# ScalarE's copy of the turned attention output moves between its two copies of the turned rows

## The chip, the core and the metric

The kernel runs on one core of a Trainium2 chip. The metric is the device time of one execution, in microseconds, as the median of several runs. TensorE (PE in the profile, its weight loads PEld), VectorE (DVE), ScalarE (ACT), GpSimd (POOL) and the DMA queue of SyncE (SP) each run their own stream of instructions in order, and meet only through semaphores.

## What is computed

64 images and 64 texts of 77 tokens become rows of 192 numbers: 1 class token, 196 image patches and 77 text tokens, together 274 rows per sample. A text encoder of two layers makes the text rows. Then one attention block and one mixture of 16 experts run over all rows. The part that matters here is the attention block, cut short:

```python
h = concatenate([tok(x), txt(x_txt)], axis=1)          # 64 x 274 x 192
n = layernorm(h)
q, k, v = elu(n @ Wq) + 1, elu(n @ Wk) + 1, n @ Wv      # 4 heads of 64
S, z = running sums over the first axis of k v^T and k  # linear attention
out = (q S) / max(q . z, 1e-6)
h = h + (out @ Wo) * sigmoid(n @ Wg)
h = h + moe(layernorm(h))                               # 16 experts, capacity 64 per sample
```

## The kernel before

Three phases follow each other: `text_phase`, `fusion_phase` and `moe_phase`. The change lies in `fusion_phase`. It is written out as 68 turns, and each turn handles several samples at different stages. In turn i the stage `a` loads and normalises sample i, `b1` makes queries, keys and values of sample i-1, `b2` finishes the attention of sample i-2, `c` does the second normalisation and the router of sample i-3, and `d` counts the slots of sample i-4. The order of the work on each engine is the order in which its `turn` function is written; nothing reorders it. The 274 rows of a sample are cut in three pieces (99, 98 and 77 rows). The width of 192 is cut into a low part (128) and a high part (64).

The end of a turn is where the change lies. Its steps on each engine are these.

- TensorE waits for `ln1` and turns the normalised rows `ln` (L944 for the low part into bank 5, L945 for the high part into bank 6), then counts up `xT_turned`. It waits for `o_ready` and turns the attention output `o` (L1119, six transposes: three for half k=0 into bank 1, with `oT_turned`, then three for half k=1 into bank 2, with `oT_turned_high`). It turns the keys (L970, `kt_turned`). Then it multiplies the turned output by `wo` (L1135, six products that the profile shows as twelve loads and twelve matmuls): k=0 for the pieces n=0, 1 and 2, then k=1 for the same. The pieces n=0 and 1 are written into bank 5, the piece n=2 into bank 6. The last of them counts up `y_done`. The next turn begins with the products of queries and keys (L995, L1000).
- ScalarE copies the turned high part of `ln` twice from bank 6, once to partitions 0 to 63 (L922) and once to partitions 64 to 127 (L923, which counts up `xT_hi`). Then it waits for `oT_turned` and copies half k=0 of the turned output from bank 1 (L926, `oT_ready`), the turned keys (L929, `kt_ready`), the exponentials of the router (L932), and in the next turn the text rows (L881, L882).
- VectorE copies the low part (L1274, `xT_lo`) and half k=1 of the output (L1277, `oT_high`), works on the router (L1282 to L1295, the last with `rp_ready`), then waits for `y_done`, gates the result (L1299 and L1301) and adds it to `h` (L1304). The second normalisation starts on that (L1189, L1194, L1197 with `var2`).
- GpSimd, after the table scatter (L855, three indirect DMAs), waits for `rp_ready`, scales three pieces (L864), adds (L867), takes a power for the second normalisation (L827 to L836, `rms_ready`), and later one for the first normalisation of the next sample (L841 to L845, `rstd1`). On `rstd1` ScalarE makes `ln` (L918, `ln1`), and so the circle closes.

Since bank 5 and bank 6 hold the turned rows until they are copied out, the products of L1135 wait for `xT_lo` and `xT_hi` besides `oT_ready`.

Of the kernel before, what the change touches and what calls it, by code (L numbers as in the profile page):

```python
# [11 lines left out]
ACT = mybir.ActivationFunctionType  # L12
# [6 lines left out]
SEQ = 1 + IMG + TXT  # L19
D = 192  # L20
D0, D1 = 128, 64
# [620 lines left out]
def fusion_phase(nc, io, out, txt, txt_aff, ident, image_dram, rows_dram, table_dram, run, wo_low, wo_high, expert_i, offs_i, sems):  # L642


    with ExitStack() as ctx:
# [226 lines left out]
        @block.scalar  # L872
        def _(act):
            act.wait_ge(made, MADE)

            def turn(i, p4, a, b1, b2, c, d):
                p2 = p4 % 2
                if a:
                    if i >= 1:
                        act.wait_ge(tx_turned, i)  # L880
                    act.activation(tx[:, 0, :], txt[:, 0, i * TXT:(i + 1) * TXT], ACT.Identity, scale=txt_aff[:, 0, 0:1], bias=txt_aff[:, 1, 0:1])  # L881
                    act.activation(tx[0:D1, 1, :], txt[0:D1, 1, i * TXT:(i + 1) * TXT], ACT.Identity,  # L882
                                   scale=txt_aff[0:D1, 0, 1:2], bias=txt_aff[0:D1, 1, 1:2]).then_inc(tx_made, 1)
                if b1:
                    q = 1 - p2
                    for n in range(4):
                        act.wait_ge(qk_done, 4 * (i - 1) + n + 1)
                        act.wait_ge(fm, 4 * (i - 1) + n + 1)
                        act.activation(e_sb[:, n, :], B[3 + n][:, 0:SEQ], ACT.Exp)  # L889
                        act.activation(r_sb[:, n, :], B[3 + n][:, 0:SEQ], ACT.Relu).then_inc(qk_read, 1)  # L890
                if a:
                    act.wait_ge(tx_turned, i + 1)
                    if i >= 4:
                        act.wait_ge(l_ready, i - 3)
                        act.wait_ge(base_ready, i - 3)
                    act.activation(h[0:TXT, p4, 2, :], B[1][0:TXT, 0:D], ACT.Copy).then_inc(text_ready, 1)
                if b2:
                    act.wait_ge(st_done, i - 1)
                    act.activation(st[:], B[0][:, 0:4 * (AD + 1)].rearrange("p (g n e) -> p g n e", g=2, n=2), ACT.Copy).then_inc(st_ready, 1)
                if b1:  # L900
                    act.wait_ge(vg_done, 4 * (i - 1) + 1)
                    act.activation(va[0:CH, q, 0:2, :, 0:AD], B[3][0:CH, :].rearrange("p (c h e) -> p c h e", c=2, h=AH), ACT.Copy).then_inc(vg_ready, 1)
                    act.wait_ge(vg_done, 4 * (i - 1) + 2)
                    act.activation(va[0:CH, q, 2, :, 0:AD], B[4][0:CH, 0:DIM].rearrange("p (h e) -> p h e", h=AH), ACT.Copy).then_inc(vg_ready, 1)
                    act.wait_ge(vg_done, 4 * (i - 1) + 3)
                    act.activation(th[:, q, 0:2, :], B[5][0:CH, 0:2 * D].rearrange("p (c n) -> p c n", c=2), ACT.Tanh, scale=0.5).then_inc(vg_ready, 1)
                    act.wait_ge(vg_done, 4 * (i - 1) + 4)
                    act.activation(th[:, q, 2, :], B[6][0:CH, 0:D], ACT.Tanh, scale=0.5).then_inc(vg_ready, 1)
                if c:
                    act.wait_ge(nT_turned, i - 2)  # L910
                    act.activation(nT[:, 0, 0:SEQ], B[1][:, 0:SEQ], ACT.Copy)
                    act.activation(nT[0:D1, 1, 0:SEQ], B[2][0:D1, 0:SEQ], ACT.Copy).then_inc(nT_ready, 1)
                if a:
                    act.wait_ge(rstd1, i + 1)
                    if i >= 1:
                        act.wait_ge(xT_turned, i)
                    for n in range(NC_):
                        mm = act.activation(ln[:, n, :], h[:, p4, n, :], ACT.Identity, scale=rs1[:, n:n + 1], bias=nb1[:, n:n + 1])  # L918
                    mm.then_inc(ln1, 1)
                if a:  # L920
                    act.wait_ge(xT_turned, i + 1)
                    act.activation(xT[0:D1, p2, 1, 0:SEQ], B[6][0:D1, 0:SEQ], ACT.Copy)  # L922
                    act.activation(xT[D1:128, p2, 1, 0:SEQ], B[6][0:D1, 0:SEQ], ACT.Copy).then_inc(xT_hi, 1)  # L923
                if b2:
                    act.wait_ge(oT_turned, i - 1)
                    act.activation(oT[:, 0, 0:SEQ], B[1][:, 0:SEQ], ACT.Copy).then_inc(oT_ready, 1)  # L926
                if b1:
                    act.wait_ge(kt_turned, i)
                    act.activation(kt[:], B[0][0:CH, :].rearrange("p (c n) -> p c n", c=2), ACT.Copy).then_inc(kt_ready, 1)  # L929
                if c:  # L930
                    act.wait_ge(ex_in, i - 2)
                    act.activation(ex[:], less[:], ACT.Exp).then_inc(ex_ready, 1)  # L932
            turns(act, turn)

        @block.tensor
        def _(pe):
# [138 lines left out]
            def turn(i, p4, a, b1, b2, c, d):  # L1075
                p2 = p4 % 2
                q2 = 1 - p2
                if b1:
                    queries_keys(i - 1, q2, attended=b2, finished=c)
                if d:  # L1080
                    counts(i - 4)
                if a:
                    pe.wait_ge(tx_made, i + 1)
                    pe.transpose(B[1][0:TXT, 0:D0], tx[:, 0, :], ident[:])
                    pe.transpose(B[1][0:TXT, D0:D], tx[0:D1, 1, :], ident[0:D1, 0:D1]).then_inc(tx_turned, 1)
                if b2:
                    if c and not b1:
                        pe.wait_ge(y_read, i - 2)
                    attend(i - 2, p2, projected=b1)
                    states(i - 2, p2)  # L1090
                if b1:
                    values_gate(i - 1, q2, attended=b2)
                if c:
                    pe.wait_ge(normed, i - 2)
                    if a:
                        pe.wait_ge(text_ready, i + 1)
                    turned(rt[:, q2, :, :], B[1], B[2]).then_inc(nT_turned, 1)
                if b2:
                    numerators(i - 2, p2, projected=b1)
                if c:  # L1100
                    pe.wait_ge(nT_ready, i - 2)
                    pe.wait_ge(slots_ready, i - 2)
                    for n in range(NC_):
                        for k in range(2):
                            mm = pe.matmul(B[7][0:CH, n * RW:(n + 1) * RW], nT[:, k, C_OFF[n]:C_OFF[n] + CH], wr[:, k, :],
                                           start=(k == 0), stop=(k == 1))
                    mm.then_inc(lg_done, 1)
                if a:
                    pe.wait_ge(ln1, i + 1)
                    if b1:  # L1110
                        pe.wait_ge(vg_ready, 4 * i)
                    turned(ln, B[5], B[6]).then_inc(xT_turned, 1)
                if b2:
                    if a and not c:
                        pe.wait_ge(text_ready, i + 1)
                    pe.wait_ge(o_ready, i - 1)
                    for k in range(2):
                        for n in range(NC_):
                            mm = pe.transpose(B[1 + k][:, C_OFF[n]:C_OFF[n] + C_LEN[n]],  # L1119
                                              o[0:C_LEN[n], 2 * n + k, :, :].rearrange("p h e -> p (h e)"),  # L1120
                                              ident[0:C_LEN[n], 0:C_LEN[n]])
                        mm.then_inc((oT_turned, oT_turned_high)[k], 1)
                if b1:
                    keys_turned(i - 1, q2)
                if b2:
                    pe.wait_ge(oT_ready, i - 1)
                    if a:
                        pe.wait_ge(xT_lo, i + 1)
                        pe.wait_ge(xT_hi, i + 1)
                    for k in range(2):  # L1130
                        if k == 1:
                            pe.wait_ge(oT_high, i - 1)
                        for n in range(NC_):
                            bank, col = (B[5], n * D) if n < 2 else (B[6], 0)
                            mm = pe.matmul(bank[0:CH, col:col + D], oT[:, k, C_OFF[n]:C_OFF[n] + CH], wo[:, k, :],  # L1135
                                           start=(k == 0 and col == 0), stop=(k == 1), skip_group_check=True)
                    mm.then_inc(y_done, 1)
# [541 lines left out]
```

## Time and profile before

| | |
|---|---|
| median of 3 runs | 2771.67 us |
| lowest to highest | 2770.77 to 2775.4 us |
| the profiled execution's own time | 2768.78 us |
| its span from the first to the last instruction | 2767.0 us |
| mean granted TensorE clock | 0.98 of full speed |
| TensorE busy | 2638.3 us, 95% of the span |
| VectorE, GpSimd, ScalarE busy | 61%, 51%, 38% |

The profile is of one execution, 1.8 us of which lie outside the span. The fusion turns run from about 830 to 1990 us after the span's start, the expert phase from about 2060 us on. The share of busy time is a first look only. What a step is worth is read from the stretch in which it runs, and there from the idle time before an instruction and what ended it.

### The profile page before, as it was taken

The numbers are of one execution on the slowest core, as the hardware profiler recorded it, in microseconds if no ns is written. First come the engines' busy times: TensorE is split into PE (matmuls) and PEld (weight loads), VectorE is DVE, ScalarE is ACT, GpSimd is POOL, SyncE is SP. The second block draws the span as 40 slices with busy tenths as digits, with TensorE's granted clock in tenths as the row PEclk, the third lists the DMA queues.
The fourth block names the chain that finished last, engine by engine and source line by source line (L and its number), as shares of the span: only waits on it lengthen the run. The fifth ranks groups of instructions, "written<-read, shape, count | busy, mean of one in ns | idle before, by whom it ended". The sixth has DMA issues, their size and how long they took to land. (4 is left out here: it accounts for less than half of the span.)

```text
span 2767.0 us, 83322 instructions
## 1 busy us (share of the span) xinstructions
PE 2638.3 (95%) x31036; PEld 2288.3 (83%) x31036; DVE 1686.4 (61%) x4771; ACT 1045.7 (38%) x2855; POOL 1407.8 (51%) x2075
## 2 busy tenths in 40 slices
PE   8999999999959999999999999999949999999998
PEld 8988885788638888888888888888749999999998
DVE  2108996799647877787778778778733333333332
ACT  1116664566434444444444544444301111111111
POOL 4404441344204676667667666766644444444443
PEclk9999999999979999999999999999959999999999
DMA  8970000000010111121121111111125555555563
GB/s 257 262 216 1 0 0 29 4 0 0 7 38 27 56 43 53 56 64 49 52 64 55 50 56 56 39 52 47 49 79 194 196 193 190 194 200 195 193 191 101
DMA packets 152495, 249.63 MB, mean 90 GB/s; under 512 B 47659, under 2 KB 112184, under 8 KB 152242
## 3 DMA queue, kind: packets, MB, share of 16 engines
q1 hardware_dynamic: 90530, 101.62, 12.8%
q10 hardware_dynamic: 35360, 99.89, 10.8%
q0 software_dynamic: 26352, 44.60, 4.7%
q8 instruction: 176, 2.88, 0.5%
q14 instruction: 77, 0.63, 0.1%
HBM read 185.06 MB, written 65.69 MB: 91 GB/s over the span
## 5 line engine op out<-in xcount | busy, mean ns | idle before, releaser
L1410 POOL DMA_INDIRECT out<-m_ob,m_ids x153 | 158.5, 1036 | 342.2 <-DVE m_ob L1545 337.1
L1533 DVE TENSOR_SCALAR m_hidT<-m_u 128x384 f32<-128x384 f32 x153 | 85.3, 557 | 277.0 <-PE m_u L1495 277.0
L1443 ACT ACTIVATE m_hidT<-m_u 128x384 f32<-128x384 f32 x153 | 75.1, 491 | 473.4 <-PE m_u L1495 473.4
L1489 PE MATMUL m_u<-m_xa,m_wi 128*128 128x128 f32 x1836 | 231.2, 276 | 1.3 <-ACT m_xa L1447 1.3
L1489 PEld LDWEIGHTS m_u<-m_xa,m_wi 128*128 128x128 f32 x1836 | 225.9, 193 | 2.2 <-issue 2.2
L855 POOL DMA_INDIRECT expert_table<-f_tid_i,f_slot x192 | 193.4, 1008 | 58.5 <-issue 53.3
L841 POOL TENSOR_TENSOR f_rs<-f_ve,f_minus_half 99x3 f32<-99x3 f32 x64 | 55.3, 864 | 282.7 <-DVE f_ve L1240 282.7
L1020 PE MATMUL f_quad<-f_wv,f_xT 128*99 128x256 f32 (+1 forms) x768 | 196.8, 391 | 0.0
L571 DVE TENSOR_REDUCE t_top<-t_scores 77x12 f32<-77x924 f32 x128 | 140.6, 1098 | 85.5 <-PE t_scores L440 85.5
L1545 DVE SCALAR_TENSOR_TENSOR m_ob<-m_y,m_rows 128x192 f32<-128x192 f32 x153 | 63.9, 418 | 197.1 <-PE m_y L1507 197.1
L864 POOL TENSOR_SCALAR f_ob<-f_rt 99x192 f32<-99x192 f32 x192 | 173.5, 914 | 18.0 <-DVE f_rt L1295 15.1
L1402 POOL DMA_INDIRECT m_rows<-token_rows,m_ids x153 | 154.9, 1013 | 53.9 <-issue 49.7
L1507 PE MATMUL m_y<-g_wo_low,m_hidT 128*128 x918 | 174.9, 327 | 0.7 <-DVE m_ob L1545 0.7
L1507 PE MATMUL m_y<-g_txt,m_hidT 128*128 x918 | 174.3, 326 | 0.0
L889 ACT ACTIVATE f_e<-f_quad 128x274 f32<-128x274 f32 x256 | 107.9, 421 | 161.9 <-PE f_quad L1000 161.8
L1507 PEld LDWEIGHTS m_y<-g_txt,m_hidT 128*128 128x128 f32 x918 | 153.5, 190 | 0.0
L1135 PE MATMUL f_quad<-f_wo,f_oT 128*99 128x192 f32 x768 | 142.3, 336 | 10.1 <-ACT f_oT L926 10.1
L1058 PE MATMUL f_quad<-f_va,f_at 128*99 128x65 f32 x1536 | 150.0, 255 | 0.0
L1020 PE MATMUL f_quad<-f_wg,f_xT 128*99 128x192 f32 (+1 forms) x768 | 146.6, 331 | 0.0
L1507 PEld LDWEIGHTS m_y<-g_wo_low,m_hidT 128*128 128x128 f32 x918 | 145.7, 191 | 1.1 <-issue 1.0
L1020 PEld LDWEIGHTS f_quad<-f_wv,f_xT 128*99 128x99 f32 (+1 forms) x768 | 116.1, 164 | 35.7 <-issue 15.9
L573 DVE TENSOR_TENSOR t_lowered<-t_scores,t_top 77x924 f32<-77x924 f32 x128 | 142.9, 1117 | 4.4
(278 smaller groups left out, 6983.1 us busy)
## 6 DMA issues: line engine op xcount, KB each, us to landing
m_wi<-in_wi ACTq DMA_DIRECT2D x153, 576.0 KB
t_patches<-in_patches SPq DMA_DIRECT2D x49, 768.0 KB, 5.2
token_rows<-f_rt SPq DMA_DIRECT2D x64, 150.0 KB
token_rows<-f_rt SPq DMA_DIRECT2D x64, 148.5 KB
image_rows<-t_image ACTq DMA_DIRECT2D x49, 192.0 KB, 5.2
f_image<-image_rows SPq DMA_DIRECT2D x128, 73.5 KB
token_rows<-f_rt SPq DMA_DIRECT2D x64, 116.7 KB
out<-f_ob SPq DMA_DIRECT2D x64, 74.2 KB
```

Of the source, the lines that this page charges most:

```text
L571: dve.tensor_reduce(out=top[:, par, :, :], in_=s, axis=AX.X, op=ALU.max).then_inc(topped, 1)
L573: dve.tensor_tensor(lowered[:, par, :, :, :], s, top[:, par, :, :].unsqueeze(3).to_broadcast(wide), ALU.subtract).then_inc(lower_done, 1)
L855: pool.indirect_dma_start(out=table_dram, out_offset=bass.IndirectOffsetOnAxis(ap=slot[rows, p2, n:n + 1], axis=0), in_=tid_i[rows, p2, n: ...
L864: mm = pool.tensor_scalar(ob[:, q, n, :], rt[:, q, n, 0:D], rt[:, q, n, 2 * D:2 * D + 1], None, ALU.mult)
L889: act.activation(e_sb[:, n, :], B[3 + n][:, 0:SEQ], ACT.Exp)
L1020: return pe.matmul(B[3 + bank][0:CH, col:col + width], xT[rows, p2, level, C_OFF[cc]:C_OFF[cc] + CH], w[rows, level, :], start=start, stop ...
L1058: mm = pe.matmul(to(n, g, r), at[:, 2 * g + r, C_OFF[n]:C_OFF[n] + CH], va[:, p2, n, 2 * g + r, :], start=False, stop=True, skip_group_che ...
L1135: mm = pe.matmul(bank[0:CH, col:col + D], oT[:, k, C_OFF[n]:C_OFF[n] + CH], wo[:, k, :], start=(k == 0 and col == 0), stop=(k == 1), skip_ ...
L1402: pool.indirect_dma_start(out=g[:, p, :], out_offset=None, in_=rows_dram, in_offset=bass.IndirectOffsetOnAxis(ap=idt[:, p:p + 1], axis=0), ...
L1410: pool.indirect_dma_start(out=out.rearrange("b t n -> (b t) n"), out_offset=bass.IndirectOffsetOnAxis(ap=idt[:, p:p + 1], axis=0), in_=ob[ ...
L1489: pe.matmul(ps_u[f // HC][:, c * TILE:(c + 1) * TILE], wi[:, w, f * 128:(f + 1) * 128], xa[:], start=(c == 0), stop=False, skip_group_chec ...
L1507: mm = pe.matmul(ps_y[:, 0:D], hidT[:, par, f, :], wo[:, ds(e, 1), f % HC, :].rearrange("p e n -> p (e n)"), start=(f == 0), stop=(f == FC ...
```

## The change

ScalarE's copy of half k=0 of the turned attention output (L926), with its wait for `oT_turned`, is moved ahead of the second copy of the turned high part (L923). TensorE no longer waits for `xT_hi` ahead of all of its `wo` products, but ahead of the first of them that writes bank 6 (k=0, n=2).

```diff
@@ ScalarE's turn
                 if a:
                     act.wait_ge(xT_turned, i + 1)
                     act.activation(xT[0:D1, p2, 1, 0:SEQ], B[6][0:D1, 0:SEQ], ACT.Copy)
-                    act.activation(xT[D1:128, p2, 1, 0:SEQ], B[6][0:D1, 0:SEQ], ACT.Copy).then_inc(xT_hi, 1)
                 if b2:
                     act.wait_ge(oT_turned, i - 1)
                     act.activation(oT[:, 0, 0:SEQ], B[1][:, 0:SEQ], ACT.Copy).then_inc(oT_ready, 1)
+                if a:
+                    act.activation(xT[D1:128, p2, 1, 0:SEQ], B[6][0:D1, 0:SEQ], ACT.Copy).then_inc(xT_hi, 1)
@@ TensorE's turn
                     pe.wait_ge(oT_ready, i - 1)
                     if a:
                         pe.wait_ge(xT_lo, i + 1)
-                        pe.wait_ge(xT_hi, i + 1)
                     for k in range(2):
                         if k == 1:
                             pe.wait_ge(oT_high, i - 1)
                         for n in range(NC_):
+                            if k == 0 and n == 2 and a:
+                                pe.wait_ge(xT_hi, i + 1)
                             bank, col = (B[5], n * D) if n < 2 else (B[6], 0)
```

## Rows read from the trace of the kernel before

**Rows 1.** The page: busy time, share of the span and instructions of each engine.
```profile
PE 2638.3 (95%) x31036; PEld 2288.3 (83%) x31036; DVE 1686.4 (61%) x4771; ACT 1045.7 (38%) x2855; POOL 1407.8 (51%) x2075
```
**Rows 2.** Busy time by stretch: stretch, length, then each engine, PEclk, DMA share, GB/s.
```profile
880.00:1400.00 520.00, 515.51 (x5182) 434.11 (x5181) 413.08 (x1485) 253.16 (x730) 359.14 (x449) 1.00 0.19 54
1400.00:1990.00 590.00, 583.57 (x5867) 490.91 (x5866) 467.72 (x1678) 284.80 (x821) 405.27 (x507) 1.00 0.18 51
```
**Rows 3.** Waits, 830 to 1990 us: waiter, waited for, us in total, times, longest.
```profile
PEld f_quad L1135 <- ACT f_oT L926: 23.0, 61, 0.6
...
PEld f_bank L1119 <- DVE f_o L1270: 9.7, 58, 0.2
```
**Rows 4.** One turn in order of time, ScalarE: start, us, engine, line, what.
```profile
1472.11 0.39 ACT L922 ACTIVATE f_xT<-f_quad 64x274 f32<-64x274 f32 x1 [0.95 <-PE f_quad L945]
1472.52 0.39 ACT L923 ACTIVATE f_xT<-f_quad 64x274 f32<-64x274 f32 x1
1472.93 0.40 ACT L926 ACTIVATE f_oT<-f_bank 128x274 f32<-128x274 f32 x1
1473.26 0.60 ACT L929 ACTIVATE f_kt<-f_bank 99x512 f32<-99x512 f32 x1
1473.75 0.23 ACT L932 ACTIVATE f_ex<-f_less 99x48 f32<-99x48 f32 x1
```
**Rows 5.** The same turn, TensorE: first three transposes of L1119, then the last five.
```profile
1472.06 0.46 PE L1119 MATMUL f_bank<-g_ident,f_o 99*128 99x99 f32 x3
...
1472.20 0.56 PE L1119 MATMUL f_bank<-g_ident,f_o 98*128 98x98 f32 x5
1472.60 0.62 PE L970 MATMUL f_bank<-g_ident,f_qk 128*99 128x128 f32 x4
```
**Rows 6.** The same turn, TensorE's weight loads.
```profile
1472.53 0.47 PEld L970 LDWEIGHTS f_bank<-g_ident,f_qk 128*99 128x99 f32 x4
1473.38 1.88 PEld L1135 LDWEIGHTS f_quad<-f_wo,f_oT 128*99 128x99 f32 x12 [0.38 <-ACT f_oT L926]
```
**Rows 7.** The same turn, VectorE.
```profile
1472.11 0.44 DVE L1274 COPY f_xT<-f_quad 128x274 f32<-128x274 f32 x1
1472.80 0.44 DVE L1277 COPY f_oT<-f_bank 128x274 f32<-128x274 f32 x1 [0.24 <-PE f_bank L1119]
...
1474.36 0.20 DVE L1293 TENSOR_REDUCE f_esum<-f_ex 99x3 f32<-99x48 f32 x1
1474.59 0.18 DVE L1295 RECIPROCAL f_rt<-f_esum 99x3 f32<-99x3 f32 x1
1475.61 0.55 DVE L1299 SCALAR_TENSOR_TENSOR f_gated<-f_th,f_quad 99x384 f32<-99x384 f32 x1 [0.85 <-PE f_quad L1135]
...
1476.47 0.79 DVE L1304 SCALAR_TENSOR_TENSOR f_h<-f_gated,f_h 99x576 f32<-99x576 f32 x1
```
**Rows 8.** The same turn, GpSimd, up to the power of the next sample.
```profile
1473.95 0.96 POOL L855 DMA_INDIRECT expert_table<-f_tid_i,f_slot  x1 [0.30 <-issue]
1474.97 2.83 POOL L864 TENSOR_SCALAR f_ob<-f_rt 99x192 f32<-99x192 f32 x3
1477.89 1.40 POOL L867 TENSOR_TENSOR f_ob<-f_ob,f_rt 99x576 f32<-99x576 f32 x1
1479.38 1.38 POOL L827 TENSOR_TENSOR f_rs<-f_ve,f_minus_half 99x3 f32<-99x3 f32 x1
...
1486.89 0.86 POOL L841 TENSOR_TENSOR f_rs<-f_ve,f_minus_half 99x3 f32<-99x3 f32 x1 [4.01 <-DVE f_ve L1240]
```
**Rows 9.** The same turn, L864's second piece alone.
```profile
1475.73 0.76 POOL L864 TENSOR_SCALAR f_ob<-f_rt 99x192 f32<-99x192 f32 x1
```
**Rows 10.** The same turn, L864's third piece alone.
```profile
1476.47 1.33 POOL L864 TENSOR_SCALAR f_ob<-f_rt 99x192 f32<-99x192 f32 x1
```
**Rows 11.** A turn two earlier, VectorE's addition to h.
```profile
1439.33 1.05 DVE L1304 SCALAR_TENSOR_TENSOR f_h<-f_gated,f_h 99x576 f32<-99x576 f32 x1
```
**Rows 12.** That earlier turn, L864's third piece.
```profile
1439.36 0.75 POOL L864 TENSOR_SCALAR f_ob<-f_rt 99x192 f32<-99x192 f32 x1
```
**Rows 13.** The next turn, ScalarE makes the normalised rows.
```profile
1488.33 1.43 ACT L918 ACTIVATE f_ln<-f_h,f_nb,f_rs 99x192 f32<-99x192 f32 x3 [1.37 <-POOL f_nb L845]
```
**Rows 14.** The next turn, TensorE's first load of the normalised rows.
```profile
1489.91 0.17 PEld L944 LDWEIGHTS f_quad<-g_ident,f_ln 99*128 99x128 f32 x1
```
**Rows 15.** The next turn, ScalarE's copy of the output.
```profile
1491.50 0.40 ACT L926 ACTIVATE f_oT<-f_bank 128x274 f32<-128x274 f32 x1
```

## Prediction

> **What bounds the kernel now.** I read the page first: TensorE is busy for 95% of the span, the others for 61% at most [rows 1]. The stretches then say where its idle time lies. In the fusion turns it is busy for 515.5 of 520 us and for 583.6 of 590 us, at the full granted clock [rows 2]. So the turn is set by TensorE's own queue, and only what stops or feeds that queue counts. The table of waits names what stops it: before the loads of L1135 the queue stands idle for 23.0 us in 61 turns, each time for ScalarE's copy L926, and before L1119 for 9.7 us in 58 turns, for VectorE [rows 3]. Last I read single turns in order of time. The copies L926 of two turns are 18.57 us apart (1472.93 and 1491.50) [rows 4, 15]. That is the turn to shorten.
>
> Matmul busy time hides part of this idle time, because matmul records overlap; the loads' idle time, 0.38 us in the turn that I read [rows 6], is the better measure, and I check it below against what ScalarE can do.
>
> **What the change removes.** In this turn ScalarE runs L922, L923 and L926 end to end, starting at 1472.11, 1472.52 and 1472.93 [rows 4]. The loads of L1135 start at 1473.38, 0.05 after L926 has ended at 1473.33 [rows 4, 6]. Without L923 ahead of it, ScalarE would be free for L926 at 1472.52, where L923 starts now. The copy also needs the first three transposes of L1119. They end at 1472.52 [rows 5]. A release takes about 0.04: the last five transposes of L1119 end at 1472.76, and VectorE's copy L1277, which waits for them, starts at 1472.80 [rows 5, 7]. So L926 can start at 1472.56, 0.37 earlier, and the loads of L1135 at 1473.01. TensorE's queue is ready by then: the last load of L970 ends at 1473.00 [rows 6]. The end of the twelve loads, and `y_done` with it, moves by 0.37.
>
> Gain on TensorE's path: 61 turns x 0.37 = 22.6 us (62 turns hold both copies; in the first of them L926 waits for the transposes and not for L923).
>
> **What it adds.** On TensorE one wait, for `xT_hi`, now stands ahead of the third product. Behind it are queued the other three products and the next turn's L995; VectorE's L1299 waits for the last product. L923 starts after L926 at the distance of back-to-back copies, 0.41, so at 1472.97 at the latest, ends at 1473.36, and is seen by TensorE at 1473.41. The third product is the fifth of twelve loads that take 1.88 together, 0.16 apart, so its load is due at 1473.01 + 4 x 0.16 = 1473.65. The wait is over 0.24 before that: cost nothing; if L923 came 0.3 later, it would cost 0.06. The trace has a wait of the same kind in the same place, for `oT_high` ahead of the fourth product, and the twelve loads run without a gap across it [rows 6], so a satisfied wait costs nothing visible. `oT_high` itself is there when L1277 ends at 1473.24 [rows 7], and is due at 1473.01 + 6 x 0.16 = 1473.97. `xT_lo` is there at 1472.55 [rows 7].
>
> On ScalarE the wait for `oT_turned` now has L923 behind it as well as L929, L932 and the text copies. L923 is needed at 1473.65, above. L929 starts at 1473.26 now, and after the change at 1472.97 + 0.41 = 1473.38 at the latest. L932 then starts at most 0.12 later, at 1473.87, and ends at 1474.10; VectorE's L1293, which needs it, starts at 1474.36 [rows 4, 7]. So both are covered, L932 by 0.2 us. No queue of DMAs is crossed.
>
> **What is late next.** Three circles could hold the turn at its old length.
>
> The first is through VectorE and GpSimd: `y_done`, L1299, L1304, the second normalisation, L827 to L836, VectorE again, L841, L918, `ln1`, the transposes, L1135. It holds the segment that is shortened, so it gets 0.37 shorter too. Between L918's end at 1489.76 and the first load of L944 at 1489.91 lies 0.15 [rows 13, 14], of which 0.05 is the release: play of 0.10.
>
> The second is GpSimd alone, and it looks full: L864 starts at 1474.97, 0.06 after the third scatter of L855 has ended at 1474.91 [rows 8], and from there to L841 it has only waits of which VectorE's work is the other end. But one of its steps stretches. Pieces of L864 take 0.76; the third one takes 1.33 [rows 9, 10]. It overlaps VectorE's L1304, which runs from 1476.47 to 1477.26, and it ends 0.54 after that one [rows 7, 10]. Two turns earlier the two started in another order within 0.03 us: there L864's third piece took 0.75, and L1304 took 1.05 in place of 0.79 [rows 7, 11, 12]. So one of the two holds the other up, and here the end of L864 is set by the end of L1304, hence by `y_done`. L867 starts 0.09 after it and L827 0.09 after L867 [rows 8, 10]. If `y_done` comes 0.37 earlier, this part of GpSimd's turn comes 0.37 earlier, until L864's own beginning holds it: unhindered, the third piece would end at 1476.47 + 0.75 = 1477.22, against 1477.80 now. That play of 0.58 less 0.37 leaves 0.21. So GpSimd's circle gives way, with 0.21 to spare.
>
> The third begins at VectorE's L1295, which does not move against the transposes. It ends at 1474.77 and releases L864 [rows 7, 8]; that is the same start of L864, with the same 0.21 to spare. VectorE is then free for L1299 at 1474.77, and `y_done` would call it at about 1475.24.
>
> All three allow the full 0.37. **The sum:** 2768.78 - 22.6 = 2746.2 us for the profiled execution. It lies 2.9 us under the median of the runs, so for a median I take 2771.67 - 22.6 = 2749.1, rounded to 2749 us. The expert phase only starts earlier.
>
> A row that speaks against this is the meeting of L864 and L1304. With the change L1304 meets L864's second piece instead of its third: 1475.73 + 0.37 = 1476.10 against 1476.47 in time counted from `y_done`, so L1304 starts 0.37 after that piece. In the earlier turn L1304, 0.03 ahead of a piece, lost 0.26 (1.05 - 0.79); whatever holds it up lets go about 0.3 after the piece has started [rows 11, 12]. By that it is just free at 0.37. The Trainium skill (SBUF — State Buffer, Who interferes with whom) says otherwise: a VectorE instruction with two SBUF inputs and a GpSimd instruction that reads SBUF exclude each other, and the first keeps the pair for the whole instruction. By that sentence alone L1304 would wait for the whole 0.76; the 0.26 of the row speaks against so long a hold.
>
> **The rivals.**
>
> A, the forecast: 2749, and 2744 to 2757 with the runs' own spread and up to 0.1 us per turn lost again at the new meetings. Chance 0.72.
>
> B, the wait moves to L944, because L864's second piece holds L1304 for its whole length. L1304 then starts at 1476.86 and not at 1476.47, 0.39 late, and so do L867, L827, L841 and `ln1`. The play at L944 (0.10) and that of L926 behind L922 (0.04) take 0.14 of it; 0.25 of the 0.37 is lost. Gain 61 x 0.12 = 7 us: 2764. If GpSimd does not give way at all, only the 0.06 ahead of L864 is won: 61 x 0.06 = 4 us, 2768. For it: GpSimd's turn looks full. Against: rows 10 to 12. Chance 0.12.
>
> C, the edit does not do what it says, because L926 is not released by the first three transposes. If it came only with all six, it would start at 1472.80, 0.13 earlier than now: 61 x 0.13 = 8 us, 2764. If ScalarE's second copy then held up the third product for all that was won, it would be 2772. For it: the ends of matmuls are modelled. Against: the 0.04 after the last transposes. Chance 0.10.
>
> D, slower: L864's pieces land later than I put them, and L1304 arrives right after the second one has started and waits for all of it. It then loses up to 0.76, less the play of 0.14, less the 0.37 won: 0.25 longer per turn, 15 us, 2787. It decides for slower once L1304 loses over 0.51, that is if it arrives within the first 0.25 us of that piece and the piece holds on to its end; I put it at 0.37. Chance 0.06.
>
> **How the numbers follow.** The likeliest is A, 2749 us. About 0.2%, 5.5 us, is what a measurement of this kernel can tell from no change. A is faster by more; of B and C about half, 0.11, is faster by more than that and the rest about the same: faster 0.83, same 0.11, slower 0.06. The range of A holds 0.72; to leave out no more than 2 in 10 it is taken up to 2764, where the nearer ends of B and C lie: 2744 to 2764.
>
> **What would show each step.** Right: L926 starts some 0.37 ahead of where L923 left it, with its wait ended by L1119; L923 after it; the idle time before L1135's loads falls from 23.0 us to under 3; no wait of L1135 for L923; the turn takes about 18.20 us; L864's third piece still ends about 0.54 after L1304. Wrong, by B: a wait of L944 for L918 in most turns, and L1304 over 1 us long. By C: idle time before L1135 stays, or moves to its fifth load. By D: L944 waits over 0.4 us a turn.

## The result, and the profile after

The kernel with the change takes 2766.58 us (median of 17 runs, 2761.86 to 2770.42) against 2773.25 us for the kernel before on the same chips (17 runs). The ratio is 0.9977, with an interval of 0.997 to 0.9985. That is a gain of 6.7 us where 22.6 us was forecast, and the time lies above the forecast's range of 2744 to 2764 us.

The wait that was to go is gone. In the waits of the kernel after, from 830 to 1990 us (waiter, waited for, us in total, times, longest), the row of L1135, now L1137, which stood for 23.0 us [rows 3], is no longer there. A new one has come in its place: the loads of the normalised rows wait for ScalarE's L918.

```profile
ACT f_ln L918 <- POOL f_nb L845: 112.8, 61, 2.8
...
PEld f_quad L945 <- ACT f_ln L918: 18.4, 41, 0.5
PE f_quad L945 <- ACT f_ln L918: 12.8, 41, 0.4
```

It waits in 41 turns of 62, which says that there are two kinds of turn. The stretches of the kernel after show the two (stretch, length, then busy time of TensorE, its loads, VectorE, ScalarE, GpSimd, then clock, DMA share and GB/s):

```profile
880.00:1180.00 300.00, 300.00 (x3044) 255.32 (x3043) 244.46 (x872) 151.14 (x433) 208.88 (x264) 1.00 0.18 51
1200.00:1590.00 390.00, 383.41 (x3877) 325.41 (x3877) 321.94 (x1113) 188.51 (x545) 271.90 (x334) 1.00 0.19 56
```

In the first 300 us TensorE is busy all the time; from 1200 us on it stands idle for 6.6 us in 390. The granted clock is 1.00 in both. Turn by turn, from each of ScalarE's copies of the output to the next, the lengths are as follows (the first turn and the last two, which are partly filled, left out):

| kernel | lengths of the turns, us |
|---|---|
| before | 18.56 to 18.57; single ones of 18.61 (near 1176 us), 20.12 (near 1600 us) and 18.71 (near 1900 us) |
| after | 17 turns of 18.19 to 18.20, one of 18.27, then 18.59 to 18.66; single ones of 18.97 (near 1284 us), 18.22 and 20.25 (near 1590 and 1600 us) and 18.94 (near 1900 us) |

So for the first 17 turns the forecast of 18.20 us held to the hundredth. Then, at about 1190 us, the turns become 0.40 us longer, longer than before the change, and stay so.

A fast turn of the kernel after, in order of time, first ScalarE, then TensorE's loads. They answer to [rows 4] and [rows 6]; the moved copy is now L925, the second copy of the high part L927.

```profile
1026.51 0.39 ACT L922 ACTIVATE f_xT<-f_quad 64x274 f32<-64x274 f32 x1 [0.89 <-PE f_quad L946]
1026.95 0.40 ACT L925 ACTIVATE f_oT<-f_bank 128x274 f32<-128x274 f32 x1
1027.37 0.39 ACT L927 ACTIVATE f_xT<-f_quad 64x274 f32<-64x274 f32 x1
```

```profile
1026.93 0.47 PEld L971 LDWEIGHTS f_bank<-g_ident,f_qk 128*99 128x99 f32 x4
1027.40 1.71 PEld L1137 LDWEIGHTS f_quad<-f_wo,f_oT 128*99 128x99 f32 x11
```

The loads of the products follow those of the keys without idle time (1026.93 + 0.47 = 1027.40), and the wait for the second copy in their midst leaves no gap.

What differs between the two kinds of turn is how GpSimd's multiplies meet VectorE's addition to `h`, now L1306. First the fast turn: VectorE's addition, L864's second piece alone, then its third (each from the turn in order of time). They answer to [rows 7, 9, 10].

```profile
1030.48 0.76 DVE L1306 SCALAR_TENSOR_TENSOR f_h<-f_gated,f_h 99x576 f32<-99x576 f32 x1
...
1030.16 0.76 POOL L864 TENSOR_SCALAR f_ob<-f_rt 99x192 f32<-99x192 f32 x1
...
1030.90 0.97 POOL L864 TENSOR_SCALAR f_ob<-f_rt 99x192 f32<-99x192 f32 x1
```

Then a slow turn of the same kernel, in the same order, with L867 and VectorE's L1199 behind them.

```profile
1399.36 0.76 DVE L1306 SCALAR_TENSOR_TENSOR f_h<-f_gated,f_h 99x576 f32<-99x576 f32 x1
1401.53 1.38 DVE L1199 TENSOR_TENSOR f_ve<-f_mv,f_eps 99x3 f32<-99x3 f32 x1
...
1399.30 1.36 POOL L864 TENSOR_SCALAR f_ob<-f_rt 99x192 f32<-99x192 f32 x1
...
1400.65 0.75 POOL L864 TENSOR_SCALAR f_ob<-f_rt 99x192 f32<-99x192 f32 x1
1401.49 1.40 POOL L867 TENSOR_TENSOR f_ob<-f_ob,f_rt 99x576 f32<-99x576 f32 x1
```

In the fast turn the second piece starts 0.32 ahead of the addition and is not held up; the third waits for the end of the addition and loses 0.2. In the slow turn the second piece starts only 0.06 ahead, and it is the one that loses: 1.36 in place of 0.76. The third follows after it, so that L867 ends 4.38 us after L1301 has started (1402.89 - 1398.51) and not 3.73 (1033.36 - 1029.63). From L867 on everything up to `ln1` comes 0.65 to 0.7 later, and TensorE waits for it:

```profile
1411.99 1.42 ACT L918 ACTIVATE f_ln<-f_h,f_nb,f_rs 99x192 f32<-99x192 f32 x3 [2.07 <-POOL f_nb L845]
...
1413.46 0.14 PEld L945 LDWEIGHTS f_quad<-g_ident,f_ln 99*128 99x128 f32 x1 [0.48 <-ACT f_ln L918]
```

GpSimd's scatter and its next L864 come behind the same work, so L864 is as late in the next turn, and meets the addition in the same way. The distances show how firm this is: L864 starts about 5.44 us after L845, the operation that releases L918, in fast and slow turns alike (but for one stall near 1600 us). The addition starts 6.51 to 6.63 us after L845 in the fast turns, where TensorE sets its time. In the longer turns, where TensorE waits for L918, it starts 6.25 us after L845 every time, and so the second piece is only 0.03 to 0.06 ahead again.

From L1301 to L841 a slow turn takes 0.71 us longer (11.99 and 11.28), yet the turn is only 0.40 longer. About 0.24 of the difference is play that TensorE had: the loads of L945 follow the end of L918 by 0.05 and not by some 0.12, and the wait of 0.17 for VectorE ahead of L1119 (now L1120), 9.7 us in 58 turns before [rows 3], is left in 18 turns alone (3.0 us). The rest was not traced.

### The profile page after: what moved, and what is told of

Its sections match the earlier page's. It is cut to its first block and busy times, and to the rows that moved or that the text cites. A ratio compares the mean times of both kernels' runs of the same rounds, so it can differ in the third digit from the quotient of the medians.

```text
span 2765.1 us, 83322 instructions
## 1 busy us (share of the span) xinstructions
PE 2633.4 (95%) x31036; PEld 2291.4 (83%) x31036; DVE 1713.8 (62%) x4771; ACT 1046.4 (38%) x2855; POOL 1412.0 (51%) x2075
## 5 line engine op out<-in xcount | busy, mean ns | idle before, releaser
L855 POOL DMA_INDIRECT expert_table<-f_tid_i,f_slot x192 | 194.1, 1011 | 58.2 <-issue 52.7
L841 POOL TENSOR_TENSOR f_rs<-f_ve,f_minus_half 99x3 f32<-99x3 f32 x64 | 55.8, 871 | 284.1 <-DVE f_ve L1242 284.1
L864 POOL TENSOR_SCALAR f_ob<-f_rt 99x192 f32<-99x192 f32 x192 | 174.1, 919 | 13.4 <-DVE f_rt L1297 10.8
L1059 PEld LDWEIGHTS f_quad<-f_va,f_at 128*99 128x99 f32 x1536 | 141.1, 169 | 4.4
```

Source lines behind the costliest of these rows:

```text
L855: pool.indirect_dma_start(out=table_dram, out_offset=bass.IndirectOffsetOnAxis(ap=slot[rows, p2, n:n + 1], axis=0), in_=tid_i[rows, p2, n: ...
L864: mm = pool.tensor_scalar(ob[:, q, n, :], rt[:, q, n, 0:D], rt[:, q, n, 2 * D:2 * D + 1], None, ALU.mult)
L1059: mm = pe.matmul(to(n, g, r), at[:, 2 * g + r, C_OFF[n]:C_OFF[n] + CH], va[:, p2, n, 2 * g + r, :], start=False, stop=True, skip_group_che ...
```

## The experiments

The theory that I took to the chip (P): the slow turns hold themselves up through this meeting, in which two operations hold each other up, and a single delay of GpSimd starts them. The rival (T, for traffic): from about 1190 us on the weight loads and stores hold up the turns. Experiments three, five, six and seven are one execution each; what they say is read from the turns in their traces and not from their times.

**One.** GpSimd's multiplies are given to ScalarE, in the changed kernel (`...` stands for lines left out; the comment is added here).

```diff
+                if d:                                   # ScalarE, after the text copies
+                    act.wait_ge(rp_ready, i - 3)
+                    for n in range(NC_):
+                        mm = act.activation(ob[:, p2, n, :], rt[:, p2, n, 0:D], ACT.Identity,
+                                            scale=rt[:, p2, n, 2 * D:2 * D + 1], bias=none[:, 0:1])
+                    mm.then_inc(filled, 1)
...
-                    pool.wait_ge(rp_ready, i - 2)
+                    pool.wait_ge(filled, 16 + i - 2)
+                    pool.wait_ge(base_ready, i - 2)
                     carry(pool, passed_pool)
-                    for n in range(NC_):
-                        mm = pool.tensor_scalar(ob[:, q, n, :], rt[:, q, n, 0:D], rt[:, q, n, 2 * D:2 * D + 1], None, ALU.mult)
-                    ch.step(mm)
-                    ch.settle()
```

> The changed kernel, with GpSimd's three multiplies of L864 made by ScalarE instead (in its idle stretch after the text copies). Theory P (port): from about 1190 us on the changed kernel's turns are 18.60 us because VectorE's addition to h (L1306) and the second multiply of L864 meet, GpSimd loses 0.6 us there, and being late makes it meet the same way in the next turn. Without those multiplies nothing is left to meet: turns of 18.20 us from the first to the last (but for the one stall near 1600 us), no wait of L945 for ScalarE, 61 x 0.37 us gained: about 2751 us, ratio to the kernel before 0.992. Theory T (traffic): from about 1190 us on something outside the circle, the loads of the expert weights and the stores, holds up the turns. Then turns of 18.6 us from about there on, and about 2766 us, ratio 0.997 to 0.998.

Measured: 2746.48 us, ratio 0.99 (0.9885 to 0.9915). Sixty turns in a row take 18.19 to 18.20 us, that near 1600 us included. What is left of GpSimd's work there is one sum (its line is now L864, the addition's L1309):

```profile
1395.84 0.76 DVE L1309 SCALAR_TENSOR_TENSOR f_h<-f_gated,f_h 99x576 f32<-99x576 f32 x1
...
1396.18 1.69 POOL L864 TENSOR_TENSOR f_ob<-f_ob,f_rt 99x576 f32<-99x576 f32 x1 [2.04 <-ACT f_ob L884]
1398.25 1.38 POOL L827 TENSOR_TENSOR f_rs<-f_ve,f_minus_half 99x3 f32<-99x3 f32 x1 [0.39 <-DVE f_ve L1202]
```

The sum starts 0.34 after the addition and waits for it (1.69 against 1.40); GpSimd has been idle for 2.04 us before, so that this costs nothing. With the same loads and stores the slow turns are gone, so T is out. The gain is 26.3 us against the kernel before beside it: 60 turns x 0.37 are some 22 us, as the forecast has it, and the stall near 1600 us, which no longer shows (18.20 and not 20.12), is 1.9 us that the forecast did not have. So that the time comes near the forecast of 2749 us is in part luck. This version beats both kernels. By itself it does not tell the meeting from a GpSimd that merely has too much to do, as it takes some 2.5 us of work per turn from it; experiments three, five and seven do.

**Two.** The same move of the multiplies in the kernel before, without the change (the diff is the same).

> The kernel before, with the same move of L864's multiplies to ScalarE and nothing of the change. Theory P: before the change TensorE's own queue sets the turn, GpSimd only follows; turns of 18.57 us as before, ratio 0.999 to 1.001. Theory G (GpSimd was the bound all along, and the change moved nothing but its meeting with VectorE): turns shorter than 18.4 us, ratio below 0.994.

Measured: 2793.87 us, ratio 1.0078 (1.0064 to 1.0091), slower by 21 us; turns of 18.94 us. No theory had that, and so the run does not answer what it was built for, whether GpSimd was the bound before. The turn shows why it is slower: VectorE's addition (L1307 here), GpSimd's sum, and TensorE's load of the next normalised rows.

```profile
1416.63 1.78 DVE L1307 SCALAR_TENSOR_TENSOR f_h<-f_gated,f_h 99x576 f32<-99x576 f32 x1
...
1416.38 1.40 POOL L864 TENSOR_TENSOR f_ob<-f_ob,f_rt 99x576 f32<-99x576 f32 x1 [1.16 <-ACT f_ob L884]
...
1430.47 0.14 PEld L947 LDWEIGHTS f_quad<-g_ident,f_ln 99*128 99x128 f32 x1 [0.29 <-ACT f_ln L921]
```

Without the change the products, and with them the addition, come later against ScalarE's multiplies. The sum now starts 0.25 ahead of the addition, and the addition takes 1.78 us in place of 0.76. It is on the way to `ln1`, and TensorE waits. So the two edits together win 26 us while each alone wins 7 us or loses 21.

**Three.** The changed kernel, GpSimd late once.

```diff
+                    if i == 8:
+                        ch.step(pool.memset(pad_ids[:], NO_ROW))
+                        ch.settle()
                     for n in range(NC_):
                         mm = pool.tensor_scalar(ob[...
```

> The changed kernel, with one extra memset of an unused table ahead of L864 in turn 8 alone, which makes GpSimd late once by some 0.5 us. Theory P: turns of 18.20 us up to there and 18.60 us from the next turn on, though nothing else is late and the weight loads have not begun; some 10 turns more at 18.60, so about 4 us longer in the profile than the changed kernel (2765.1 us). Theory T: one turn is longer by at most 0.5 us, then 18.20 us again until about 1190 us.

Measured: span 2771.7 us, one time of 2773.5. Five turns of 18.19 to 18.20 us, one of 18.70, then 18.59 to 18.61 from there on (with single longer ones, as in the changed kernel), some 220 us ahead of where the changed kernel tips. The memset and its settling:

```profile
956.78 0.54 POOL L864 MEMSET f_pad_ids<- 128x513 int32 x1
957.41 1.93 POOL L867 TENSOR_SCALAR f_ob<-f_rt 99x192 f32<-99x192 f32 x2
```

One delay of 0.6 us in one turn made the later turns 0.4 us longer, as P says and T does not. A GpSimd that was merely full would have been full ahead of the memset too.

**Four.** ScalarE's order alone; TensorE waits for both copies ahead of all its products, as before the change.

```diff
                         pe.wait_ge(xT_lo, i + 1)
+                        pe.wait_ge(xT_hi, i + 1)
...
-                            if k == 0 and n == 2 and a:
-                                pe.wait_ge(xT_hi, i + 1)
```

> ScalarE's new order alone: TensorE waits for both copies of the high part ahead of all its wo products, as before. L925 runs some 0.4 us earlier, but the first load of the products waits for L927, which ends when L926 ended before. Turns of 18.57 us, idle time before the products' first load 0.37 us as before with L927 as its end: ratio 0.999 to 1.001. If the products start earlier all the same, xT_hi was not what they wait for: 18.2 us and a gain as in the changed kernel.

Measured: ratio 1.0021 (1.0012 to 1.0031), turns of 18.68 us. The load follows the second copy (L927: 1403.00 + 0.39 = 1403.39), with 0.12 between them and not 0.05:

```profile
1402.58 0.40 ACT L925 ACTIVATE f_oT<-f_bank 128x274 f32<-128x274 f32 x1
1403.00 0.39 ACT L927 ACTIVATE f_xT<-f_quad 64x274 f32<-64x274 f32 x1
...
1403.51 0.25 PEld L1136 LDWEIGHTS f_quad<-f_wo,f_oT 128*99 128x99 f32 x2 [0.48 <-ACT f_oT L925]
```

So the order gains nothing without the later wait, and costs 0.11 us per turn, which was not expected; why the release is 0.07 longer stays open.

**Five.** The changed kernel, GpSimd early once.

```diff
-                    for n in range(NC_):
+                    for n in range(NC_ if i != 32 else 2):
                         mm = pool.tensor_scalar(ob[...
```

> The changed kernel, with the third multiply of L864 left out in turn 32 alone (one piece of one sample keeps stale numbers), so that GpSimd is early once by some 0.75 us. Theory P: the slow turns hold themselves up, so one early turn ends them: 18.60 us up to there, then 18.20 us again until something else makes GpSimd late (the stall near 1600 us, some 9 turns on, at the latest); about 4 us less than the changed kernel's 2765.1 us. Theory T: one turn shorter by at most 0.4 us, then 18.60 us again.

Measured: span 2759.7 us, 2761.51 us in one time. The turns tip at 1190 us as in the changed kernel; eleven turns of 18.58 to 18.98 us follow; then the relief, and eleven of 18.18 to 18.20 us, until a turn of 19.54 us near 1600 us tips them again. A turn that was made early once cured the ones after it: nothing outside holds them up. Once the changed kernel does the same by itself, near 1585 us. The second piece starts 0.07 ahead there (before rounding), a little more than in the other slow turns, and goes first:

```profile
1585.43 0.98 DVE L1306 SCALAR_TENSOR_TENSOR f_h<-f_gated,f_h 99x576 f32<-99x576 f32 x1
...
1585.37 0.77 POOL L864 TENSOR_SCALAR f_ob<-f_rt 99x192 f32<-99x192 f32 x1
```

VectorE loses 0.22 and GpSimd nothing, and the turn takes 18.22 us. The stall near 1600 us then brings the slow turns back.

**Six.** The kernel before, late once (the memset of experiment three).

> The kernel before, with the extra memset ahead of L864 in turn 8 alone (0.62 us in the changed kernel). Theory P: before the change the second multiply starts 0.12 us after VectorE's L1299 and not 0.50, so being late by 0.62 brings it to 0.74, just short of the 0.80 at which VectorE goes ahead of it: one or two turns longer by at most 0.5 us, then 18.57 us again; the time of the kernel before. If it tips over all the same, turns of 18.60 us, which is 0.03 us longer only: under 2 us in all.

Measured: span 2768.4 us, 2770.23 us in one time, against 2770.97 us beside it. The turn of the memset and the eleven after it take 18.56 to 18.57 us; two later ones take 18.78 and 18.79 (near 1176 and 1288 us), and why stays open. In the turn of the memset the second piece still starts 0.15 ahead of the addition, so a delay of 0.6 us does not turn the order round in the kernel before. A longer one does, for one turn. Near 1600 us GpSimd stands idle for 2.2 us ahead of L855, in the kernel before as in experiment five. In the kernel before the addition then starts ahead of all three pieces:

```profile
1606.43 0.90 DVE L1304 SCALAR_TENSOR_TENSOR f_h<-f_gated,f_h 99x576 f32<-99x576 f32 x1
...
1606.94 1.03 POOL L864 TENSOR_SCALAR f_ob<-f_rt 99x192 f32<-99x192 f32 x1
```

That turn takes 20.12 us, and in the next one the second piece is 0.59 ahead again and the turn takes 18.57 us. In experiment five the same stall ends the turns of 18.20 us. So in these traces the late order keeps itself going with the change and not without it.

**Seven.** The changed kernel, late once by less: `pad_ids[:, 0:8]` in the memset of experiment three.

> The changed kernel, with a memset of 8 columns in place of 513 ahead of L864 in turn 8 alone: late once by some 0.15 to 0.2 us. Theory P: the second multiply then starts at about 0.70 us, ahead of the 0.80 of the slow turns; GpSimd keeps going first and turns of 18.20 us follow up to about 1190 us, as in the changed kernel. If it tips over here too, the room of the fast turns is under 0.2 us.

Measured: span 2762.3 us, 2764.14 us in one time. All turns stay at 18.19 to 18.20 us until the kernel tips near 1190 us as it does without the memset. In the delayed turn the second piece (its line is now L867) starts 0.19 ahead of the addition, and goes first:

```profile
954.15 0.84 DVE L1309 SCALAR_TENSOR_TENSOR f_h<-f_gated,f_h 99x576 f32<-99x576 f32 x1
...
953.96 0.76 POOL L867 TENSOR_SCALAR f_ob<-f_rt 99x192 f32<-99x192 f32 x1
```

The addition loses 0.08 there, the piece nothing. With 0.32 ahead neither loses, with 0.19 VectorE loses a little, with 0.07 it loses 0.22 (above), and with 0.06 GpSimd loses 0.6.

What tips the changed kernel itself near 1190 us is seen in its trace: VectorE's L1218 of one turn starts 0.45 after GpSimd's power L836 has ended (1182.48), where it is 0.10 in the other turns, and no release that the profile shows explains it.

```profile
1182.93 0.42 DVE L1218 SCALAR_TENSOR_TENSOR f_rt<-f_ln,f_rms,f_lnw 99x192 f32<-99x192 f32 x1 [0.91 <-DVE f_ln L1209]
...
1181.57 0.91 POOL L836 TENSOR_TENSOR f_rms<-f_ms,f_minus_half 99x3 f32<-99x3 f32 x1
...
1186.83 0.86 POOL L841 TENSOR_TENSOR f_rs<-f_ve,f_minus_half 99x3 f32<-99x3 f32 x1 [4.36 <-DVE f_ve L1242]
```

The delay passes through VectorE to GpSimd, whose L841 has waited 4.36 and not 4.00, and in the next meeting the second piece starts 0.05 ahead in place of 0.36. All nine traces have the 0.45 in this same turn. The changed kernel and experiments five and seven tip in it; the kernel before has a turn of 18.61 us, then 18.57. That this delay is what tips the changed kernel is read from the order of time; no run takes it away. What VectorE waits for there was not tried.

## Why the prediction was wrong

The removed wait was sized rightly: 0.37 us per turn, with turns of 18.20 us in the 17 turns that ran as drawn, and in 60 of experiment one. The moved wait cost nothing, as forecast. The later copy of the keys cost nothing that shows. That `oT_turned` is there in time, against rival C, held too.

The step that failed is the second circle: "So GpSimd's circle gives way, with 0.21 to spare." It gives way only while nothing is late, and so 17 turns and not 61 won the 0.37. I took the spare for a cushion that a late turn uses up and the next one has again. In fact, with the change, the meeting has two orders that keep themselves going. Before it, the second piece of L864 started 0.74 ahead of L1304 (1476.47 - 1475.73) [rows 7, 9]; the change moves the addition towards it, to 0.32 ahead, and a delay of 0.35 brings it to where VectorE goes first. From then on the way to `ln1` is 0.65 to 0.7 longer, GpSimd stays late, and the turn is 18.60 us. Traffic as a cause is ruled out by experiments one, three and five, and a GpSimd that merely has too much to do by three and five. The rows of the order reversing within 0.03 us were in front of me [rows 11, 12]; I used them to price one meeting, and did not ask what the loser of it would meet in the next turn. Nor did I weigh the one turn of the kernel before in which VectorE started 0.35 late. The step ahead of it held: at a lead of 0.30 to 0.36, forecast as 0.37, the addition loses nothing.

The rivals B and D were near in place and wrong in sense. They let GpSimd's second piece hold up VectorE. The fast turns show that it does not (L1306 takes 0.76 there), and in the slow turns it is VectorE that holds up GpSimd, for 0.6 us. B's first sign, a wait of L944 (now L945) for L918 in most turns, did come, and at 0.48 us in the turn shown it is D's sign too; B's second, an addition of over 1 us, did not. On the way of holding, the Trainium skill (SBUF — State Buffer, Who interferes with whom) has the first of the two keep the pair of ports that they share for its whole instruction. Experiment two comes near that: the addition began 0.25 after a sum of 1.40 us and lost 1.02 of the 1.15 us that were left. By their records the fast turns do not agree for the shorter multiplies: an addition that starts 0.32 after a piece of 0.76 us loses nothing. The runs show that the two operations hold each other up and for how long; that the place is a port they do not show.

The profiled execution's account: 17 turns x 0.37 is 6.3 us won; some 40 turns of 18.60 to 18.65 against 18.57 give back 1 to 3 us. From ScalarE's first copy of the output to its last it takes 1167.6 us and not 1172.4, 4.8 us less. Its time is only 1.9 us shorter than the profiled one of the kernel before, because its first copy comes 3.5 us later (845.2 and 841.7 us). That start moves without the change as well: it is at 841.6 us in experiment seven. So part of the spread of 2761.86 to 2770.42 us is made ahead of the fusion turns; where the executions without a trace tip is not known.

## What to carry to other kernels

Before counting a gain per turn over all turns, look for pairs of operations on two engines that exclude each other, and ask what happens after one late turn: if the loser comes as late to the next meeting, one delay costs every later turn. Compare the distance at which such a pair meets before and after the edit with the largest single delay in the trace, not with the mean. Where the meeting is near, move one of the two to an engine with idle time together with the edit; here each of the two alone was worth little or less than nothing, and both together 26 us.

## What was not expected of the hardware

Of a GpSimd multiply and a VectorE addition on SBUF operands, it is not the one whose record starts first that goes first: GpSimd's second piece lost with leads of 0.03 to 0.06 us (some 150 slow turns in four traces) and won with 0.07 us (once, near 1585 us) and 0.19 us (experiment seven), and its third piece won when its record started 0.03 us after the addition's [rows 11, 12]. The two engines thus hold each other up where no semaphore stands between them. A release of TensorE by ScalarE took 0.12 us in experiment four, where the semaphore that came last was the third of three waits in a row, against 0.05 before the change, where it was the first [rows 4, 6]. And moving GpSimd's three multiplies per turn to an engine with idle time made the kernel before 0.8% slower.
